# A fused transformer block on one core: the tokens between two networks normalised and transposed in halves, the first chunk's values and phases written ahead of the scores

## The chip, the cores and the metric

The kernel runs on one core of a Trainium2 chip. The metric is the device time of the whole program in microseconds, the median of some runs. One execution is also recorded by the hardware profiler; the rows below are of that one.

## What is computed

2048 tokens of 128 numbers pass through three steps, each with a residual: half of a mixture of 8 experts (each token goes to its best expert), an attention that is a running sum over the tokens, and the same experts again. Each step works on layer-normalised tokens.

```
x = x + 0.5 * ffn(layernorm(x))
x = x + attn(layernorm(x))
x = x + 0.5 * ffn(layernorm(x))

attn:  z      = causal_conv4(x @ in_proj_w) + conv_b          # 128 values, 128 gates, 32 scores
       p      = exp(clip(score_scale * z[scores], -20, 20))   # one for each of 32 heads
       p_w    = p * time_weight
       phi    = x_val * theta                                 # 4 angles for each value
       re, im = cumsum(p_w * poly * cos(phi)), cumsum(p_w * poly * sin(phi))
       den    = cumsum(p_w)
       y      = rmsnorm([re, im] / den) @ [W_re; W_im] * silu(z[gates]) @ out_proj_w
```

## The kernel before

**Tiles and chunks.** The tokens are 16 tiles of 128 rows, `xr[:, n, :]`, in 4 groups of 4 tiles. A group is also a chunk of 512 tokens in attention. For matmuls the tokens are needed transposed, `xT` (128 features by 3 + 2048 tokens; three columns of zeros stand ahead for the convolution).

**Order.** There is no scheduler. Each engine runs the list that is written in its block (`block.tensor`, `block.vector`, `block.scalar`, `block.gpsimd`, `block.sync`), strictly in that order, and waits where the code says `wait_ge(semaphore, count)`. So what is written ahead on an engine delays all that follows it.

**Around the change.** Steps are numbered by q: q = NG + g is group g (NG = 4) of the tokens between the first network and attention. Scattered rows of the network come back through memory into `xr`, in four loads with semaphores `s_x1[g]`.

- `norm(1)` on VectorE: statistics of 16 tiles (`row_stats`, L1135), small operations on 16 columns (`moments`, L1142 to L1148), a reciprocal; ScalarE takes the root (`roots(1)`, L581), VectorE the shifts (L1164, semaphore `rstd_ready`). Then the tokens are normalised into `xn`: ten tiles on VectorE (L1154), six on ScalarE (`normalise(1)`, L537).
- `keep_warm(20)` on TensorE (L794): 20 matmuls whose result nobody reads, once the first load has come.
- `turn(q)` (L804): four transposes of a group, in order q = 4 to 7, into four banks. `to_free(q)` copies a bank into `xT`: groups 0 and 1 on ScalarE (L570), groups 2 and 3 on VectorE (L1438).
- `scores()` (L906, L907) needs all of `xT` and writes `p_x` and `p_y`; `score_copy()` on ScalarE takes them to `zs` (L641, L642); `score_weights()` on VectorE does the convolution and the clip into `sx` (L1316 to L1319); `score_exp()` on ScalarE is the Exp (L646); `time_weights()` on VectorE makes `pw` (L1324).
- `project_values(c)` (L917): four taps of the convolution, each a matmul of 512 tokens, into `p_a` (c even) or `p_d` (c odd). `values(c)` on ScalarE gives `val` (L636). `first_phases(m0)` gives two of the four angles of chunk 0, `ub`, straight from `p_a` (L665). `first_reduce(m)` on VectorE takes whole turns off (L1344, L1345). `cosine(0, h)` on ScalarE (L674, L676) needs two reduced angles.
- `project_gates(0)` (L924) is cut in two, and between the halves stands `weights(0)` (L937), which spreads `pw` over the features into `p_c`. It waits for `pw_ready`. `envelope(0)` on VectorE (L1363) needs it, and GpSimd's polynomial `ga` (L466, L467).
- ScalarE holds one table of functions at a time. One-column activations into `spare` bring the next one in ahead of its use: Sqrt (L721), Exp (L726), and Silu with Sin (`gate_table`, L551).

A word on the rows of a profile: a float matmul of one instruction shows as two in the trace, so four taps are x8.

Of the kernel before, what the change touches and what calls it, by code (L numbers as in the profile page):

```python
# [24 lines left out]
ALU = mybir.AluOpType  # L25
ACT = mybir.ActivationFunctionType
# [5 lines left out]
NT = L // P  # L32
# [45 lines left out]
def build(nc, x, gate_w, gate_b, w1, b1, w2, b2, in_w, conv_w, conv_b, theta, score_par, deriv,  # L78
          norm_scale, w_reim, out_w, out):
    with ExitStack() as ctx:  # L80
# [293 lines left out]
        def _(pool):  # L374
# [121 lines left out]
            def normalise_group(g):  # L496

                pool.wait_ge(rstd_ready, 3)
# [29 lines left out]
        def _(act):  # L528
            def normalise(f):

                act.wait_ge(rstd_ready, f + 1)
                if f:
                    act.wait_ge(xt_done, NG)
                    act.wait_ge(s_pairs, 16 * 2 * NG)
                for g in range(NG):
# [17 lines left out]
            def group_roots(i, at):  # L553

                act.wait_ge(var_ready, 2 + i + 1)
                nc.scalar.activation(ln[:, 6, at], ln[:, 7, at], ACT.Sqrt).then_inc(sd_ready, 1)

            def normalise_group(g):

                act.wait_ge(rstd_ready, 3 + g // 2)  # L560
# [17 lines left out]
            def roots(f):  # L578

                act.wait_ge(var_ready, f + 1)  # L580
                nc.scalar.activation(ln[:, 6, :], ln[:, 7, :], ACT.Sqrt).then_inc(sd_ready, 1)  # L581
# [12 lines left out]
            roots(0)  # L594
            normalise(0)
# [126 lines left out]
            roots(1)  # L722
            normalise(1)
            to_free(NG)
            to_free(NG + 1)
            nc.scalar.activation(spare[:, 0:1], ones_b[:, 0:1], ACT.Exp)  # L726
            score_copy()
            values(0)
            first_phases(0)
            score_exp()  # L730
            first_phases(2)
# [55 lines left out]
        def _(pe):  # L787
# [122 lines left out]
            def project_values(c):  # L910
# [5 lines left out]
                for j in range(CK):  # L916
                    last = mm(p_val[c % 2][:, :], cw_sb[:, j, 0:D], xT[:, CH * c + j:CH * c + j + CH], start=(j == 0), stop=(j == CK - 1))  # L917
                last.then_inc(zv_done, 1)
# [190 lines left out]
        def _(dve):  # L1109
# [47 lines left out]
            def norm(f):  # L1157

                row_stats(0, NT, (s_x, s_x1)[f])
                moments(0, NT, ln[:, 5, :])  # L1160
                v.reciprocal(ln[:, 7, :], ln[:, 5, :]).then_inc(var_ready, 1)
                dve.wait_ge(sd_ready, f + 1)

                stt(ln[:, 3, :], ln[:, 4, :], -1.0, ln[:, 6, :], ALU.mult, ALU.mult).then_inc(rstd_ready, 1)  # L1164
                if f:
                    dve.wait_ge(xt_done, NG)
                    dve.wait_ge(s_pairs, 16 * 2 * NG)
                for g in range(NG):
                    normalise(NG * f + g, GT * g, ln[:, 6, :], GT * g)
# [240 lines left out]
            def shifts(i, n0, nt):  # L1410
                at = slice(n0, n0 + nt)
                dve.wait_ge(sd_ready, 2 + i + 1)
# [27 lines left out]
            norm(0)  # L1440
# [99 lines left out]
```

## Time and profile before

| what | value |
|---|---|
| median of 3 runs | 261.66 us (259.01 to 262.5) |
| time of the profiled execution | 262.29 us |
| its span on the core | 260.2 us |
| mean granted TensorE clock | 0.915 |
| TensorE busy | 224.5 us, 86% |
| VectorE busy | 200.2 us, 77% |
| ScalarE busy | 124.6 us, 48% |
| GpSimd busy | 128.7 us, 49% |

The span is from the first to the last instruction of the core; 2.1 us lie around it. The first network ends at about 80 us, attention lasts from about 92 to 177, the second network from 200 to the end. Busy shares are means over stages that differ much; what bounds a stage is read from that stage. Fillers count as busy on TensorE.

### The profile page before, as it was taken

To read this page: it belongs to the slowest core of one execution; us is meant where nothing else is said; L and a number is where in the kernel's file an instruction comes from.
4 is the path that set the end of the run, shared out by engine and by line. 5 is a ranking of instruction groups with operands and counts; after the bars stand their busy time and mean duration, and the time that the engine had idled before them with its cause. 6 is when DMAs were issued, how large, how long until landed. Compare 5 with 4: busy or idle time off the path is not lost.

```text
span 260.2 us, 4360 instructions
## 1 busy us (share of the span) xinstructions
PE 224.5 (86%) x1327; PEld 154.6 (59%) x1327; DVE 200.2 (77%) x567; ACT 124.6 (48%) x192; POOL 128.7 (49%) x145
## 2 busy tenths in 40 slices
PE   3959399999980989999999999997969799999940
PEld 1514199999980354343344353584844599999940
DVE  3959468999986868989999899777158278999840
ACT  2500234445323267999999797515200444453300
POOL 8372777155552003477989885004003777255560
PEclk9988979999996599999999999997559899999995
DMA  6799733110113200000000000003700333101010
GB/s 183 216 361 384 271 103 99 45 35 30 42 41 105 77 3 0 0 0 0 0 3 0 0 0 3 3 0 109 216 0 0 102 103 102 32 31 43 32 40 10
DMA packets 19349, 18.36 MB, mean 71 GB/s; under 512 B 2944, under 2 KB 16512, under 8 KB 19200
## 3 DMA queue, kind: packets, MB, share of 16 engines
q1 hardware_dynamic: 16768, 11.80, 14.5%
q0 software_dynamic: 2560, 6.30, 7.8%
q8 instruction: 11, 0.18, 0.3%
q14 instruction: 10, 0.08, 0.1%
HBM read 11.80 MB, written 6.29 MB: 70 GB/s over the span
## 4 chain that ended last, share of the span: by engine, by line
PE 66%; SPq 7%; DVE 7%; DMA 7%; issue 6%; POOL 3%; ACT 0%; POOLq 0%; DVEq 0%; ACTq 0%
PE p_a L868 8%; PE p_b L868 8%; PE p_y L877 7%; PE p_m L877 6%; PE p_x L985 6%; PE p_y L985 6%; PE p_b L924 5%; PE p_b L794 3%; DMA rows<-pairs,tok_i 3%; PE p_a L917 3%; PE p_a L826 3%; SPq L362 2%; POOL out_x L446 2%; SPq L348 2%; PE p_c L937 2%
## 5 line engine op out<-in xcount | busy, mean ns | idle before, releaser
L614 ACT COPY w_now<-w_sb 128x644 f32 x46 | 33.4, 731 | 24.3 <-DVE rows L1244 12.6
L440 POOL DMA_INDIRECT rows<-pairs,tok_i x32 | 32.7, 1022 | 16.8 <-issue 9.2
L794 PE MATMUL p_b<-ones_b 128*128 128x512 bf16 x101 | 31.4, 477 | 10.6 <-DMA xr<-x_rows 6.7
L1235 DVE TENSOR_SCALAR hT<-p_a,w_now 128x128 f32<-128x128 f32 x96 | 27.0, 344 | 12.1 <-PE p_a L868 11.5
L794 PEld LDWEIGHTS p_b<-ones_b 128*128 128x128 bf16 x101 | 11.7, 120 | 26.7 <-issue 14.2
L877 PE MATMUL p_y<-w_sb,hT 128*128 x192 | 26.3, 282 | 0.9 <-DVE hT L1235 0.9
L868 PE MATMUL p_a<-imb,w_now 128*128 x192 | 26.7, 284 | 0.1
L1235 DVE TENSOR_SCALAR hT<-p_b,w_now 128x128 f32<-128x128 f32 x88 | 24.8, 344 | 2.1 <-PE p_b L868 1.5
L868 PE MATMUL p_b<-imb,w_now 128*128 x176 | 25.0, 288 | 0.0
L877 PEld LDWEIGHTS p_y<-w_sb,hT 128*128 128x128 f32 x192 | 24.2, 198 | 1.3 <-issue 1.3
L868 PEld LDWEIGHTS p_a<-imb,w_now 128*128 128x128 f32 x192 | 24.1, 197 | 0.8 <-issue 0.5
L446 POOL DMA_INDIRECT x_rows<-rows,tok_i x16 | 15.7, 984 | 17.5 <-DVE rows L1252 17.2
L446 POOL DMA_INDIRECT out_x<-rows,tok_i x16 | 15.8, 984 | 16.9 <-DVE rows L1252 16.6
L877 PE MATMUL p_m<-w_sb,hT 128*128 x176 | 23.3, 276 | 0.0
L868 PEld LDWEIGHTS p_b<-imb,w_now 128*128 128x128 f32 x176 | 23.0, 204 | 0.2
L877 PEld LDWEIGHTS p_m<-w_sb,hT 128*128 128x128 f32 x176 | 21.4, 192 | 0.0
L477 POOL TENSOR_TENSOR imb<-rows,w_now 128x2048 f32<-128x2048 f32 x4 | 18.6, 4640 | 2.6 <-DVE cs L1352 1.6
L466 POOL TENSOR_SCALAR ga<-val,dmix 128x512 f32<-128x512 f32 x4 | 4.1, 1015 | 25.0 <-ACT val L636 25.0
L1244 DVE SCALAR_TENSOR_TENSOR rows<-w_now,maskh,rows 128x128 f32 x46 | 15.7, 342 | 0.0
L985 PE MATMUL p_x<-num,wbd_sb 128*128 128x512 f32 x32 | 15.6, 610 | 0.0
L1387 DVE TENSOR_TENSOR_SCAN num<-imb,num,p_t 128x512 f32<-128x512 f32 x12 | 14.4, 1260 | 1.1 <-POOL imb L477 1.1
L985 PE MATMUL p_y<-num,wbd_sb 128*128 128x512 f32 x32 | 15.1, 604 | 0.0
(250 smaller groups left out, 419.9 us busy)
## 6 DMA issues: line engine op xcount, KB each, us to landing
w_sb<-in_w SPq DMA_DIRECT2D x2, 2048.0 KB, 8.9
pairs<-xn SPq DMA_DIRECT2D x8, 256.0 KB, 3.8
pairs<-xr SPq DMA_DIRECT2D x8, 256.0 KB, 3.9
xr<-in_x SPq DMA_DIRECT2D x4, 256.0 KB, 3.7
xr<-x_rows SPq DMA_DIRECT2D x4, 256.0 KB, 3.7
cw_sb<-in_conv_w SPq DMA_DIRECT2D x1, 512.0 KB, 4.0
w_sb<-in_b SPq DMA_DIRECT2D x1, 512.0 KB, 8.9
rows<-pairs,tok_i POOLq DMA_INDIRECT x32, 2.8
```

The source lines that it names most:

```text
L440: g_.indirect_dma_start(out=rows[:, b, :, :].rearrange("p i d -> p (i d)"), out_offset=None, in_=pairs[:, :], in_offset=bass.IndirectOffse ...
L446: g_.indirect_dma_start(out=dst[:, :], out_offset=bass.IndirectOffsetOnAxis(ap=tok_i[:, b:b + 1], axis=0), in_=rows[:, b, 1, :], in_offset ...
L477: return g_.tensor_tensor(dst, src, g_of(c).rearrange("p (a m) -> p a m", a=1).broadcast_to(list(dst.shape)), ALU.mult)
L614: nc.scalar.copy(w1_now[:, i % 3, :], w1_sb[:, bass.ds(e, 1), :].rearrange("p a h -> p (a h)")).then_inc(w1_ready, 1)
L794: mm(p_b[:, :], ones_b[:, :], ones, start=True, stop=True)
L868: last = mm(p_h[i % 2][:, P * j:P * (j + 1)], w1_now[:, i % 3, P * j:P * (j + 1)], xsT[:, bass.ds(b, 1), :].rearrange("p a n -> p (a n)"), ...
L877: last = mm(p_ys[i % 2][:, 0:P], hT[:, i % 2, P * j:P * (j + 1)], w2_sb[:, bass.ds(e, 1), j, :].rearrange("p a d -> p (a d)"), start=(j == ...
L924: last = mm(p_b[:, :], cw_sb[:, j, D:2 * D], xT[:, CH * c + j:CH * c + j + CH], start=(j == 0), stop=(j == CK - 1))
L985: return mm(p_hd[c % 2][:, :], wbd_sb[:, i, :, :].rearrange("p k h -> p (k h)"), num[:, i, :], start=(i == 0), stop=(i == 2 * M - 1))
L1235: last = ts(hT[:, i % 2, P * j:P * (j + 1)], p_h[i % 2][:, P * j:P * (j + 1)], w1_now[:, i % 3, HID + j:HID + j + 1], 0.0, ALU.add, ALU.max)
L1244: stt(x, w1_now[:, i % 3, HID + HC:WID], maskh[:, i:i + 1], x, ALU.mult, ALU.add).then_inc(xb_ready, 1)
L1387: v.tensor_tensor_scan(num[:, M + m, :], imb[:, m, :], unread[:, :], num[:, M + m, CH - 1:CH] if c else 0.0, ALU.add, ALU.bypass).then_inc ...
```

## The change

1. `norm(1)` becomes `norm_half(0)` and `norm_half(1)`. Each does the statistics, the small operations and the root for two groups and normalises them. ScalarE's `roots` and `normalise` are cut the same way, with its copies of groups 0 and 1 between the halves. The counts of `var_ready`, `sd_ready` and `rstd_ready` that later steps wait for go up by one.
2. TensorE transposes groups 0 and 1, multiplies the values of chunk 0, transposes groups 2 and 3, does two of four taps of chunk 1's values, then the scores, then the other two taps.
3. ScalarE takes `values(0)` and `first_phases(0)` ahead of the Exp table and of `score_copy()`, and `first_phases(2)` behind that table and ahead of `score_copy()`.
4. VectorE does `first_reduce(0)` and `first_reduce(1)` ahead of `score_weights()`, and `first_reduce(2)` ahead of `time_weights()`.

```diff
@@ ScalarE
-            roots(1)
-            normalise(1)
+            roots(2, slice(0, 2 * GT))
+            normalise(0, 2, 2)
             to_free(NG)
             to_free(NG + 1)
-            nc.scalar.activation(spare[:, 0:1], ones_b[:, 0:1], ACT.Exp)
-            score_copy()
+            roots(3, slice(2 * GT, NT))
+            normalise(2, 2, 3)
             values(0)
             first_phases(0)
+            nc.scalar.activation(spare[:, 0:1], ones_b[:, 0:1], ACT.Exp)
+            first_phases(2)
+            score_copy()
             score_exp()
-            first_phases(2)
             gate_table()
@@ TensorE
-            def project_values(c):
+            def project_values(c, taps=range(CK)):
...
-                for j in range(CK):
+                for j in taps:
...
-                last.then_inc(zv_done, 1)
+                if CK - 1 in taps:
+                    last.then_inc(zv_done, 1)
...
             turn(NG)
             turn(NG + 1)
+            pe.wait_ge(wz_ready, 1)
+            pe.wait_ge(wbd_ready, 2 * M)
+            xT_wait(NG)
+            project_values(0)
             turn(NG + 2)
             turn(NG + 3)
-            pe.wait_ge(wz_ready, 1)
-            pe.wait_ge(wbd_ready, 2 * M)
             xT_wait(NG + 1)
+            project_values(1, (0, 1))
             xT_wait(2 * NG - 1)
             scores()
-            project_values(0)
-            project_values(1)
+            project_values(1, (2, 3))
             project_gates(0, (0, 1))
             weights(0)
@@ VectorE
+            def norm_half(h):
+
+                at = slice(2 * GT * h, 2 * GT * (h + 1))
+                row_stats(2 * GT * h, 2 * GT, s_x1)
+                moments(2 * GT * h, 2 * GT, ln[:, 5, at])
+                v.reciprocal(ln[:, 7, at], ln[:, 5, at]).then_inc(var_ready, 1)
+                dve.wait_ge(sd_ready, 2 + h)
+                stt(ln[:, 3, at], ln[:, 4, at], -1.0, ln[:, 6, at], ALU.mult, ALU.mult).then_inc(rstd_ready, 1)
+                if h == 0:
+                    dve.wait_ge(xt_done, NG)
+                    dve.wait_ge(s_pairs, 16 * 2 * NG)
+                for g in (2 * h, 2 * h + 1):
+                    normalise(NG + g, GT * g, ln[:, 6, :], GT * g)
...
-            norm(1)
+            norm_half(0)
+            norm_half(1)
             to_free(NG + 2)
             to_free(NG + 3)
-            score_weights()
             first_reduce(0)
             first_reduce(1)
+            score_weights()
+            first_reduce(2)
             time_weights()
-            first_reduce(2)
             first_reduce(3)
             envelope(0)
```

**Where instructions stand.** The lists below are the programs' own order on an engine. TensorE before, from the last of the four pairs of score matmuls to the spread of the weights (`p_c<-sx`):

```order
L906 MATMUL p_x<-xT,inw_sb 32x512
L907 MATMUL p_y<-xT,inw_sb 32x3
L917 MATMUL p_a<-xT,cw_sb 128x512 x4
L917 MATMUL p_d<-xT,cw_sb 128x512 x4
L924 MATMUL p_b<-xT,cw_sb 128x512 x2
L937 MATMUL p_c<-sx,expand 128x512
L924 MATMUL p_b<-xT,cw_sb 128x512 x2
```

TensorE now, at the transposes, with the first two taps of chunk 1 (`p_d`) and the first pair of scores:

```order
L806 MATMUL p_d<-ident,xn 128x128 x4
L919 MATMUL p_a<-xT,cw_sb 128x512 x4
L806 MATMUL p_c<-ident,xn 128x128 x4
L806 MATMUL p_b<-ident,xn 128x128 x4
L919 MATMUL p_d<-xT,cw_sb 128x512 x2
L908 MATMUL p_x<-xT,inw_sb 32x512
L909 MATMUL p_y<-xT,inw_sb 32x3
```

and from the last pair of scores to the spread:

```order
L908 MATMUL p_x<-xT,inw_sb 32x512
L909 MATMUL p_y<-xT,inw_sb 32x3
L919 MATMUL p_d<-xT,cw_sb 128x512 x2
L927 MATMUL p_b<-xT,cw_sb 128x512 x2
L940 MATMUL p_c<-sx,expand 128x512
L927 MATMUL p_b<-xT,cw_sb 128x512 x2
```

The values of chunk 0 (`p_a`) moved ahead of two groups of transposes, and the scores from ahead of all values into the middle of chunk 1's.

ScalarE before, from the copies of the transposed tokens to the load ahead of the cosine:

```order
L570 COPY xT<-p_t 128x512
L570 COPY xT<-p_d 128x512
L726 ACT_TABLE_LOAD
L726 ACTIVATE spare<-ones_b 128x1
L641 COPY zs<-p_y 128x3
L642 COPY zs<-p_x 128x512
L636 ACTIVATE val<-p_a,cbv_sb 128x512
L665 ACTIVATE ub<-p_a,thb_sb,th_sb 128x512 x2
L646 ACTIVATE sx<-sx 128x512
L665 ACTIVATE ub<-p_a,thb_sb,th_sb 128x512 x2
L551 ACT_TABLE_LOAD
```

ScalarE now, from the same copies to the same load:

```order
L570 COPY xT<-p_d 128x512
L581 ACTIVATE ln<-ln 128x8
L537 ACTIVATE xn<-xr,ln 128x128 x3
L636 ACTIVATE val<-p_a,cbv_sb 128x512
L665 ACTIVATE ub<-p_a,thb_sb,th_sb 128x512 x2
L730 ACT_TABLE_LOAD
L730 ACTIVATE spare<-ones_b 128x1
L665 ACTIVATE ub<-p_a,thb_sb,th_sb 128x512 x2
L641 COPY zs<-p_y 128x3
L642 COPY zs<-p_x 128x512
L646 ACTIVATE sx<-sx 128x512
L551 ACT_TABLE_LOAD
```

The copy of the scores (`zs`) moved behind `val`, all four angles (`ub`) and the Exp table; the Exp itself (`sx`) now stands right behind it, and right ahead of the next load.

VectorE before, from its copies of the transposed tokens to the third reduction:

```order
L1438 COPY xT<-p_c 128x512
L1438 COPY xT<-p_b 128x512
L1316 TENSOR_SCALAR sx<-zs,sp_sb 128x512
L1318 SCALAR_TENSOR_TENSOR sx<-zs,sp_sb,sx 128x512 x3
L1319 TENSOR_SCALAR sx<-sx 128x512
L1344 TENSOR_SCALAR vb<-ub 128x512
L1345 TENSOR_TENSOR vb<-vb,ub 128x512
L1344 TENSOR_SCALAR vb<-ub 128x512
L1345 TENSOR_TENSOR vb<-vb,ub 128x512
L1324 TENSOR_TENSOR sx<-sx,tw 128x512
L1344 TENSOR_SCALAR vb<-ub 128x512
L1345 TENSOR_TENSOR vb<-vb,ub 128x512
```

VectorE now, the same stretch:

```order
L1454 COPY xT<-p_c 128x512
L1454 COPY xT<-p_b 128x512
L1360 TENSOR_SCALAR vb<-ub 128x512
L1361 TENSOR_TENSOR vb<-vb,ub 128x512
L1360 TENSOR_SCALAR vb<-ub 128x512
L1361 TENSOR_TENSOR vb<-vb,ub 128x512
L1332 TENSOR_SCALAR sx<-zs,sp_sb 128x512
L1334 SCALAR_TENSOR_TENSOR sx<-zs,sp_sb,sx 128x512 x3
L1335 TENSOR_SCALAR sx<-sx 128x512
L1360 TENSOR_SCALAR vb<-ub 128x512
L1361 TENSOR_TENSOR vb<-vb,ub 128x512
L1340 TENSOR_TENSOR sx<-sx,tw 128x512
```

The work on `sx` moved behind two reductions (pairs into `vb`), and a third reduction between it and the product with `tw`.

## Rows read from the trace of the kernel before

**Rows 1.** Stretch and length, then busy us of PE, PEld, DVE, ACT, POOL.

```profile
100.00:128.00 28.00, 27.88 (x65) 11.35 (x64) 26.36 (x29) 27.73 (x31) 18.50 (x13) 1.00 0.00 0
```

**Rows 2.** Shares of the chain that ended last, by engine.

```profile
PE 66%; SPq 7%; DVE 7%; DMA 7%; issue 6%; POOL 3%; ACT 0%; POOLq 0%; DVEq 0%; ACTq 0%
```

**Rows 3.** TensorE in order of time: start, us, engine, line, operation.

```profile
84.37 7.13 PE L794 MATMUL p_b<-ones_b 128*128 128x512 bf16 x20 [6.71 <-DMA xr<-x_rows]
91.34 0.60 PE L804 MATMUL p_t<-ident,xn 128*128 128x128 f32 x4
91.78 0.60 PE L804 MATMUL p_d<-ident,xn 128*128 128x128 f32 x4
...
94.28 1.09 PE L906 MATMUL p_x<-xT,inw_sb 128*32 128x512 f32 x8 [1.03 <-DVE xT L1438]
...
95.34 3.70 PE L917 MATMUL p_a<-xT,cw_sb 128*128 128x512 f32 x8
...
102.32 1.88 PE L924 MATMUL p_b<-xT,cw_sb 128*128 128x512 f32 x4
104.31 1.12 PE L937 MATMUL p_c<-sx,expand 32*128 32x512 f32 x2
```

**Rows 4.** VectorE in order of time, the same stretch.

```profile
86.46 1.65 DVE L1135 BATCH_NORM_STATS2 st<-xr 128x6 f32<-128x128 f32 x8 [0.39 <-DMA xr<-x_rows]
88.14 0.19 DVE L1142 TENSOR_TENSOR ln<-st 128x16 f32<-128x16 f32 x1
...
89.77 2.65 DVE L1154 TENSOR_SCALAR xn<-xr,ln 128x128 f32<-128x128 f32 x10
...
96.17 0.55 DVE L1316 TENSOR_SCALAR sx<-zs,sp_sb 128x512 f32<-128x512 f32 x1 [2.03 <-ACT zs L642]
...
99.11 0.43 DVE L1319 TENSOR_SCALAR sx<-sx 128x512 f32<-128x512 f32 x1
...
100.96 1.64 DVE L1345 TENSOR_TENSOR vb<-vb,ub 128x512 f32<-128x512 f32 x1
...
103.58 0.68 DVE L1324 TENSOR_TENSOR sx<-sx,tw 128x512 f32<-128x512 f32 x1
...
106.31 0.74 DVE L1363 SCALAR_TENSOR_TENSOR w_now<-ga,dmix,p_c 128x512 f32<-128x512 f32 x1
```

**Rows 5.** ScalarE in order of time, the same stretch.

```profile
92.67 0.58 ACT L570 COPY xT<-p_d 128x512 f32<-128x512 f32 x1
...
95.54 0.59 ACT L642 COPY zs<-p_x 128x512 f32<-128x512 f32 x1
99.08 0.69 ACT L636 ACTIVATE val<-p_a,cbv_sb 128x512 f32<-128x512 f32 x1 [2.95 <-PE p_a L917]
99.67 1.44 ACT L665 ACTIVATE ub<-p_a,thb_sb,th_sb 128x512 f32<-128x512 f32 x2
100.99 0.63 ACT L646 ACTIVATE sx<-sx 128x512 f32<-128x512 f32 x1
...
102.98 1.28 ACT L551 ACT_TABLE_LOAD   x1
...
104.38 1.04 ACT L674 ACTIVATE cs<-vb 128x1024 f32<-128x1024 f32 x1
```

**Rows 6.** GpSimd in order of time, the same stretch.

```profile
100.73 1.32 POOL L467 TENSOR_TENSOR ga<-ga,val 128x512 f32<-128x512 f32 x1
```

**Rows 7.** Busy times as in rows 1; behind POOL the granted clock (PEclk).

```profile
15.60:17.90 2.30, 0.06 (x2) 0.02 (x2) 1.98 (x6) 0.00 (x0) 1.89 (x7) 1.00 1.12 332
18.00:20.00 2.00, 2.00 (x7) 0.70 (x6) 1.62 (x6) 0.00 (x0) 1.30 (x5) 0.52 1.15 340
20.00:22.00 2.00, 2.00 (x7) 0.67 (x6) 1.93 (x5) 0.51 (x1) 1.24 (x2) 0.63 1.15 346
79.50:80.00 0.50, 0.00 (x0) 0.00 (x0) 0.47 (x3) 0.00 (x0) 0.50 (x1) 0.52 0.11 33
184.00:186.00 2.00, 2.00 (x8) 1.36 (x7) 0.00 (x0) 0.00 (x0) 0.00 (x0) 0.50 0.83 241
```

More of the change, by code:

```diff
@@ L496, in normalise_group @@
             def normalise_group(g):
-                pool.wait_ge(rstd_ready, 3)
+                pool.wait_ge(rstd_ready, 4)
                 pool.wait_ge(xt_done, 2 * NG)
@@ L528, in _, with normalise @@
         def _(act):
-            def normalise(f):
-                act.wait_ge(rstd_ready, f + 1)
-                if f:
+            def normalise(n0, nt, count):
+                act.wait_ge(rstd_ready, count)
+                if count == 2:
                     act.wait_ge(xt_done, NG)
                     act.wait_ge(s_pairs, 16 * 2 * NG)
-                for g in range(NG):
+                for g in range(n0, n0 + nt):
                     for n in range(GT * g + V_TILES[g], GT * (g + 1)):
@@ L553, in group_roots @@
             def group_roots(i, at):
-                act.wait_ge(var_ready, 2 + i + 1)
+                act.wait_ge(var_ready, 3 + i + 1)
                 nc.scalar.activation(ln[:, 6, at], ln[:, 7, at], ACT.Sqrt).then_inc(sd_ready, 1)
             def normalise_group(g):
-                act.wait_ge(rstd_ready, 3 + g // 2)
+                act.wait_ge(rstd_ready, 4 + g // 2)
                 act.wait_ge(xt_done, 2 * NG)
@@ L576, in tokens_in_block, with roots @@
                 nc.scalar.activation(in_blk[:, :, 1, :], in_blk[:, :, 2, :], ACT.Identity, scale=tok_no[:, 0:1]).then_inc(in_blk_ready, 1)
-            def roots(f):
-                act.wait_ge(var_ready, f + 1)
-                nc.scalar.activation(ln[:, 6, :], ln[:, 7, :], ACT.Sqrt).then_inc(sd_ready, 1)
+            def roots(count, at):
+                act.wait_ge(var_ready, count)
+                nc.scalar.activation(ln[:, 6, at], ln[:, 7, at], ACT.Sqrt).then_inc(sd_ready, 1)
             def time_weights():
@@ L593, in _ @@
             nc.scalar.activation(spare[:, 0:1], ones_b[:, 0:1], ACT.Sqrt)
-            roots(0)
-            normalise(0)
+            roots(1, slice(0, NT))
+            normalise(0, NG, 1)
             to_free(0)
@@ L1155, in normalise, with norm_first @@
                        ALU.subtract, ALU.mult).then_inc(xn_ready, 1)
-            def norm(f):
-                row_stats(0, NT, (s_x, s_x1)[f])
+            def norm_first():
+                row_stats(0, NT, s_x)
                 moments(0, NT, ln[:, 5, :])
                 v.reciprocal(ln[:, 7, :], ln[:, 5, :]).then_inc(var_ready, 1)
-                dve.wait_ge(sd_ready, f + 1)
+                dve.wait_ge(sd_ready, 1)
                 stt(ln[:, 3, :], ln[:, 4, :], -1.0, ln[:, 6, :], ALU.mult, ALU.mult).then_inc(rstd_ready, 1)
-                if f:
+                for g in range(NG):
+                    normalise(g, GT * g, ln[:, 6, :], GT * g)
+            def norm_half(h):
[6 more added lines that the diff above has]
+                if h == 0:
                     dve.wait_ge(xt_done, NG)
                     dve.wait_ge(s_pairs, 16 * 2 * NG)
-                for g in range(NG):
-                    normalise(NG * f + g, GT * g, ln[:, 6, :], GT * g)
+                for g in (2 * h, 2 * h + 1):
+                    normalise(NG + g, GT * g, ln[:, 6, :], GT * g)
             def route(f):
@@ L1411, in shifts @@
                 at = slice(n0, n0 + nt)
-                dve.wait_ge(sd_ready, 2 + i + 1)
+                dve.wait_ge(sd_ready, 3 + i + 1)
                 stt(ln[:, 3, at], ln[:, 4, at], -1.0, ln[:, 6, at], ALU.mult, ALU.mult).then_inc(rstd_ready, 1)
@@ L1438, in to_free @@
                 v.tensor_copy(xT[:, PAD + CH * g:PAD + CH * (g + 1)], p_turned(q)[:, :]).then_inc(xTv_ready, 1)
-            norm(0)
+            norm_first()
             to_free(2)
```

## The prediction

> **What bounds the kernel now.** The first two views to read are the shares of the chain and the table of busy time by stretch. From 100 to 128 us TensorE is busy 27.88 of 28 us, ScalarE 27.73 and VectorE 26.36 [rows 1]: in attention no engine has room to take back a delay, and the chain that ended last is TensorE for 66% of the span [rows 2]. So whatever the change does ahead of that stretch is handed on to the end almost whole. The place to study is therefore the 20 us between the first expert network and the point from which attention runs full.
>
> The next view is TensorE in order of time [rows 3]. At 84.37 it starts 20 filler matmuls, and they keep it until 91.34, though the normalised tokens come earlier: VectorE starts to write them at 89.77 [rows 4]. Then come four transposes of a group (0.44 us from one group to the next), 1.03 us idle until the last copy of the transposed tokens, the scores at 94.28, values of chunks 0 and 1 from 95.34 to 102.32 (6.98 us, so 3.49 for a chunk and 1.75 for half its taps), the first half of the gates, and at 104.31 the spread of the weights. That last one waits for `pw`, which needs the whole way of the scores: scores, `zs`, `sx`, Exp, product with `tw`.
>
> The last two are VectorE and ScalarE in order of time [rows 4, 5]. ScalarE copies the scores at 95.54, VectorE works on `sx` from 96.17 to 99.54 (99.11 plus 0.43) while TensorE still multiplies the values. **The way of the scores is hidden**: it uses time in which VectorE and ScalarE wait for the values anyway (ScalarE waits 2.95 us before 99.08). From 99.08 ScalarE never stops: values, two phases, Exp, two phases, table load, cosine at 104.38.
>
> **The halves of the norm.** Times are those of the profiled execution (span 260.2 us, its own time 262.29 us). The half-width chain needs, by the full-width rows, half of 16 statistics (1.65 for 8), the small operations (1.63 from 88.14 to 89.77) and 5 of the 10 normalisations (0.27 each): the first half is ready at about 89.1, under the filler, which I cost at nothing; without that cover it would save about 2 us. The second half follows on VectorE: 89.1 + 1.65 + 1.4 gives variances at about 92. But ScalarE now stands in its queue at the copies of groups 0 and 1, until about 93.0, then takes the root; the tokens are ready at about 94.6. TensorE is then in the values of chunk 0, so this also costs nothing. The second chain of small operations (eight rows, about 1.6 us) lies in time in which VectorE waited before. No DMA and no instruction of GpSimd or SyncE moves; only counts that they wait for change.
>
> **TensorE's new order.** The transpose of group 0 ends at 91.94, its copy takes 0.58 [rows 5], and with 0.05 and 0.14 us of handing over the values of chunk 0 start at **92.7**, 2.6 us sooner than 95.34. They end at 96.2; two groups of transposes give 97.1; half of chunk 1's values 98.85 (the copies of groups 2 and 3, about 0.6 us each, fit in there); the scores (1.06 us, from 94.28 to 95.34) 99.9; the other half 101.65; the first half of the gates 103.4. So TensorE reaches its wait for `pw` 0.65 us earlier than before (102.32 against 101.65). That is the whole gain: the 1.03 us idle is gone, and 0.5 of a new wait stands in its place.
>
> **The way of the scores in the new order.** Here every step is an engine that must do something else first.
> ScalarE: values at 96.4 instead of 99.08 (2.64 sooner), two phases until 98.5, then the load of the Exp table, 1.28, which lay in idle time before and is now in the row: 99.8. A small activation and two phases end at 101.3, and then `zs` until **101.9**. Before it was 96.13: 5.8 us later.
> VectorE: the copies end at 98.2; two reductions follow. The first product meets GpSimd's on `ga` as before [rows 4, 6]: 1.64 us where a product of the same shape takes 0.68 at 103.58, ending 0.55 after GpSimd's 102.05. GpSimd comes 2.64 sooner, so the first two reductions end by 101.0. VectorE then waits 0.9 us for `zs`; whether the meeting costs 0 or 0.95 therefore changes nothing. `sx` takes 3.37 us (96.17 to 99.54): **105.3**.
> ScalarE waits from 101.9 until then, 3.4 us, Exp until 106.0, table load 1.28, small activation, cosine at **107.4**. Before 104.38: 3.0 later.
> VectorE: before, the product with `tw` and two reductions took 2.73 us (103.58 to 106.31), so 1.06 each for a reduction when the product is 0.6 to 0.7. Reduction 2 lasts until 106.3, the product until 107.0: that is `pw`. TensorE's spread starts at **107.04** instead of 104.31: **2.7 later**, after an idle time of 3.6 us. Reduction 3 and the envelope follow: 108.2 instead of 106.31.
>
> So the three engines enter the full stretch 2.7 (TensorE), 3.0 (ScalarE) and about 2.5 (VectorE, at its product with the cosine, which waits for ScalarE) late. TensorE is the one that sets the end, and it needs nothing of ScalarE within 0.3 us there, so I take 2.7.
>
> **The clock.** TensorE's idle time of 3.6 us is the other term. The rows have two stops of such a kind at full clock. In 15.60 to 17.90 it was busy 0.06 us, and the granted clock was 0.52 over the next 2 us and 0.63 over the 2 after [rows 7]: TensorE ran at 1.2 GHz instead of 2.4 for about 3.4 us. After the first network it stopped at 77.66 (the filler's row at 84.37 has 6.71 us idle before it) and the clock was 0.52 over 79.50 to 80.00 [rows 7], so it was at the lower level within about 2 us. A stop of 3.6 us is longer than it took the clock to fall in either case. The price: 3.4 us at half speed loses 1.7 us of matmuls if it all falls on work, about 0.85 if it begins 1.9 us after the stop and the rest of the stop is part of it, nothing if the clock holds, 3.4 if it stays low for a second time as long. I take 1.3, between the middle two. What follows is full on TensorE, so it is not given back.
> The Trainium skill ("TensorE: Matmul & The Clock Gate", Part 1) has the throttled state as the default, which activity releases. The rows above agree; by this rule a wait put into dense matmuls is paid for twice, which speaks against the change.
>
> **The table load.** The small activation behind the load of 102.98 let the cosine start at 104.38: a switch costs 1.28 us and 0.12 more. The loads are as many as before, one of them moved onto the way to `zs`, and that is in the sum. The Trainium skill ("ScalarE: Activation LUTs", What ACT_TABLE_LOAD costs) puts a drain of about 1.38 us beside the load. By that the way of the scores would be an estimated 1.4 us longer and the change would cost 5.4 us in place of 4.0; the row at 104.38 leaves no room for it.
>
> **The sum.** 2.7 plus 1.3 is **4.0 us**: 262.29 becomes 266.3, and against the median of the runs shown, 261.66 (the profiled execution is 0.63 above it), **265.7**.
>
> **The rivals.**
> 1. *The clock holds* in the stop. For it: the stop is bordered by dense matmuls on both sides, where the two of the trace had lighter work about them. Against it: in both the clock was at the lower level some 2 us after the stop began, and this one is 3.6 us long. It gives 2.7: 264.4.
> 2. *The clock stays low twice as long*, or falls again in the lighter stretch behind attention. For it: behind attention the clock stood at 0.50 over whole stretches though TensorE was busy in them [rows 7]. Against it: that work is of small matmuls, while the full rows of attention are not. 2.7 plus 3.4 gives 6.1: 267.8. This decides once low clock covers more than about 5 us of full work.
> 3. *Not slower*: the values are sooner by 2.6 us, and TensorE passes its wait without one. It needs `zs` before `sx` is wanted: ScalarE would have to copy the scores before 98.3, so that `pw` comes by 103.4. The written order puts that copy behind the scores themselves at 99.9 and behind two phases; against it stands that engines take their queues in order. If some cover that I don't see carries the 2.7, TensorE's lead of 0.65 is left: 261.0. With the whole lead of the values, 2.6, it is 259.1.
> 4. *The change does nothing of what it says*, because the filler holds the transposes at 91.34. That is true of the halves by themselves (0), but the order behind them changes all the same; 261.7.
> The skill's drain is priced at 5.4 above, 267.1; the row at 104.38 leaves it 1 in 100.
>
> **How the numbers follow.** Forecast (fall of the clock, 264.9 to 266.9) 0.47; rival 1 (263.6 to 264.9) 0.26; rival 2 and the drain 0.13; rival 3 0.08; rival 4 0.06. The runs before lie between 259.01 and 262.5, so a median of three may itself be off by 1 us. The range 262.3 to 267.9 takes in the forecast, rival 1, and the near end of rival 2; it leaves out rivals 3 and 4 and the far part of rival 2, under 2 in 10. 2% is 5.2 us, and a measurement of this kernel tells about that from no change: below 256.4 there is next to nothing, 0.02; above 266.9 lie rival 2, the drain and a little of the forecast's edge, 0.18; the rest, 0.80, is within 2%.
>
> **What would show it.** In the profile of the changed kernel: the transposes still begin at 91.3 and the values of chunk 0 at 92.7; ScalarE's `val` at 96.4; `zs` at about 101.9, with ScalarE idle 3.4 us before Exp and VectorE idle 0.9 before `sx`; TensorE idle 3.6 us before the spread of `pw` at 107.0; the granted clock at half in the 3.4 us around it. The span of attention from there on is as long as before, plus the clock's share. The forecast is wrong if VectorE's or GpSimd's work in 97 to 101 is slowed beyond the wait of 0.9 us, if ScalarE's phases run longer beside TensorE's writes, or if the clock keeps full speed; and the sign is wrong only if attention has slack on TensorE that the full rows hide.

## The result and the profile after

| | median | lowest to highest | runs |
|---|---|---|---|
| before | 260.78 us | 258.76 to 262.5 | 6 |
| changed | 266.13 us | 263.95 to 267.67 | 6 |

The ratio is 1.0209, 95% interval 1.0142 to 1.0276: 3.7 to 7.2 us slower. Ratios leave out executions over 1.5% above the fastest of their kernel and medians don't: beside b_halves, b_gates, c_best20 and c_best, below, that is 17 of 29 executions of the kernel before and none or one of theirs, so that these four ratios stand 0.4 to 0.9% above those of the medians, and the traces of after_again and c_best are themselves of executions so left out. The prediction was 265.7 us, 4.0 us slower.

The profiled execution of the changed kernel took 263.95 us (span 261.8), only 1.66 more than that of before. It is the fastest of its six, and why it shows so little comes out at the end of this section.

TensorE of the changed kernel in order of time (start, us, engine, line, operation, idle before and what ended it), to be laid beside [rows 3]:

```profile
85.65 6.00 PE L796 MATMUL p_b<-ones_b 128*128 128x512 bf16 x20 [6.54 <-DMA xr<-x_rows]
91.48 0.60 PE L806 MATMUL p_t<-ident,xn 128*128 128x128 f32 x4
...
92.85 3.67 PE L919 MATMUL p_a<-xT,cw_sb 128*128 128x512 f32 x8 [0.33 <-ACT xT L570]
...
101.92 1.88 PE L927 MATMUL p_b<-xT,cw_sb 128*128 128x512 f32 x4
107.10 1.12 PE L940 MATMUL p_c<-sx,expand 32*128 32x512 f32 x2 [3.30 <-DVE sx L1340]
...
110.70 4.56 PE L919 MATMUL p_a<-xT,cw_sb 128*128 128x512 f32 x8
...
179.65 1.03 PE L796 MATMUL p_b<-ones_b 128*128 128x512 bf16 x4
...
191.25 1.95 PE L828 MATMUL p_a<-gw_sb,xT 128*128 128x8 f32 x16
```

The loads of the tokens came 1.28 us later here (85.65 against 84.37), but the fillers took 6.00 us in place of 7.13, so the transposes start at 91.48 against 91.34. From there both kernels can be read on one clock. The values of chunk 0 start at 92.85 (predicted 92.7, before 95.34), the gates at 101.92, and then TensorE is idle **3.30 us** (3.6 predicted, as it came 0.3 later to the gates' end) until the spread of `pw` at **107.10** (predicted 107.04, before 104.31). The values of chunk 2 take 4.56 us where four taps take 3.67 ahead of the wait.

ScalarE of the changed kernel, beside [rows 5]:

```profile
96.56 0.69 ACT L636 ACTIVATE val<-p_a,cbv_sb 128x512 f32<-128x512 f32 x1 [1.76 <-PE p_a L919]
...
98.60 1.28 ACT L730 ACT_TABLE_LOAD   x1
99.90 0.20 ACT L730 ACTIVATE spare<-ones_b 128x1 f32<-128x1 bf16 x1
...
101.37 0.60 ACT L642 COPY zs<-p_x 128x512 f32<-128x512 f32 x1
105.42 0.63 ACT L646 ACTIVATE sx<-sx 128x512 f32<-128x512 f32 x1 [3.44 <-DVE sx L1335]
...
107.47 1.04 ACT L674 ACTIVATE cs<-vb 128x1024 f32<-128x1024 f32 x1
```

VectorE of the changed kernel, beside [rows 4]:

```profile
98.65 1.65 DVE L1361 TENSOR_TENSOR vb<-vb,ub 128x512 f32<-128x512 f32 x1
...
102.01 0.55 DVE L1332 TENSOR_SCALAR sx<-zs,sp_sb 128x512 f32<-128x512 f32 x1 [0.64 <-ACT zs L642]
...
106.36 0.68 DVE L1340 TENSOR_TENSOR sx<-sx,tw 128x512 f32<-128x512 f32 x1
...
109.72 1.23 DVE L1368 TENSOR_TENSOR cs<-cs,w_now 128x1024 f32<-128x1024 f32 x1 [0.65 <-ACT cs L676]
```

The times stand within 0.3 us of the prediction's: `val` at 96.56, the load of the Exp table at 98.60, `zs` until 101.97, ScalarE's 3.44 us of waiting for `sx`, the cosine at 107.47. VectorE's first product meets GpSimd's again (1.65 us), and its wait for `zs` is 0.64 where 0.9 was forecast. The new way of the scores can be read down these two lists.

The granted clock of the changed kernel in three stretches (busy us of PE, PEld, DVE, ACT, POOL, then the clock):

```profile
108.00:110.00 2.00, 2.00 (x5) 0.86 (x5) 1.13 (x3) 1.97 (x3) 0.00 (x0) 0.80 0.00 0
110.00:112.00 2.00, 2.00 (x4) 0.86 (x3) 1.97 (x2) 1.97 (x3) 1.55 (x2) 0.50 0.00 0
112.00:114.00 2.00, 2.00 (x5) 0.87 (x4) 2.00 (x3) 2.00 (x3) 0.94 (x1) 0.84 0.00 0
```

TensorE's wait is followed by a fall to the lower level, 1.2 GHz: 0.80, 0.50 and 0.84 are together 3.4 us of it, and there is matmul work in all of them.

For the end of attention take the four fillers behind the last outputs, 179.65 here. TensorE of the kernel before, with the same fillers and a later set of 16 small matmuls, the logits of the second network:

```profile
175.16 1.03 PE L794 MATMUL p_b<-ones_b 128*128 128x512 bf16 x4
...
186.76 3.59 PE L826 MATMUL p_a<-gw_sb,xT 128*128 128x8 f32 x16
```

The fillers are 4.49 us later now. Less 0.14 at the transposes it is 4.35: **2.65 of a later `pw` and 1.70 of the clock**. Then the execution shown gets 2.9 us back, and that is luck: the second set of logits ran at 2.4 GHz and took 1.95 us, where in the trace of before it ran at 1.2 GHz and took 3.59, and the second network had less of the lower clock too. Both kernels spread by 3 to 4 us from run to run; that this is mostly such luck of the clock is likely by these rows, and not shown.

### The profile page after: what moved, and what is told of

It reads as the page before. It is cut to its first block, busy times and chain, and to the rows that moved or that the text cites. A ratio compares the mean times of both kernels' runs of the same rounds, so it can differ in the third digit from the quotient of the medians.

```text
span 261.8 us, 4369 instructions
## 1 busy us (share of the span) xinstructions
PE 222.8 (85%) x1327; PEld 152.1 (58%) x1327; DVE 201.3 (77%) x576; ACT 124.9 (48%) x193; POOL 129.4 (49%) x145
## 4 chain that ended last, share of the span: by engine, by line
PE 64%; DVE 9%; DMA 8%; issue 5%; SPq 4%; POOL 4%; ACT 3%; POOLq 0%; DVEq 0%; ACTq 0%
PE p_a L870 8%; PE p_b L870 7%; PE p_y L879 7%; PE p_m L879 6%; PE p_x L988 6%; PE p_y L988 5%; PE p_b L927 5%; DMA rows<-pairs,tok_i 3%; PE p_a L919 3%; PE p_b L796 3%; SPq L362 2%; POOL out_x L446 2%; PE p_a L828 2%; PE p_c L940 2%; DMA pairs<-xr 2%
## 5 line engine op out<-in xcount | busy, mean ns | idle before, releaser
L440 POOL DMA_INDIRECT rows<-pairs,tok_i x32 | 33.5, 1047 | 17.1 <-issue 9.2
L796 PE MATMUL p_b<-ones_b 128*128 128x512 bf16 x101 | 30.5, 466 | 10.4 <-DMA xr<-x_rows 6.5
L870 PE MATMUL p_b<-imb,w_now 128*128 x176 | 24.3, 283 | 0.0
L870 PEld LDWEIGHTS p_b<-imb,w_now 128*128 128x128 f32 x176 | 22.2, 198 | 0.2
L466 POOL TENSOR_SCALAR ga<-val,dmix 128x512 f32<-128x512 f32 x4 | 3.5, 880 | 26.4 <-ACT val L636 26.4
L477 POOL TENSOR_TENSOR cs<-cs,w_now 128x1024 f32<-128x1024 f32 x6 | 14.1, 2365 | 3.4 <-ACT cs L676 3.4
L927 PE MATMUL p_b<-xT,cw_sb 128*128 128x512 f32 x32 | 15.5, 624 | 0.0
```

Of the source, the lines that this page charges most:

```text
L440: g_.indirect_dma_start(out=rows[:, b, :, :].rearrange("p i d -> p (i d)"), out_offset=None, in_=pairs[:, :], in_offset=bass.IndirectOffse ...
L477: return g_.tensor_tensor(dst, src, g_of(c).rearrange("p (a m) -> p a m", a=1).broadcast_to(list(dst.shape)), ALU.mult)
L796: mm(p_b[:, :], ones_b[:, :], ones, start=True, stop=True)
L870: last = mm(p_h[i % 2][:, P * j:P * (j + 1)], w1_now[:, i % 3, P * j:P * (j + 1)], xsT[:, bass.ds(b, 1), :].rearrange("p a n -> p (a n)"), ...
L927: last = mm(p_b[:, :], cw_sb[:, j, D:2 * D], xT[:, CH * c + j:CH * c + j + CH], start=(j == 0), stop=(j == CK - 1))
```

## The experiments

Each was compared with the kernel before on the same chip in five rounds; the medians stand beside each other in the table. For each trace two distances are read: **A**, from the first transpose to the spread of `pw` (the way to `pw`), and **B**, from there to the fillers behind attention (the rest of attention on TensorE).

| kernel | A | B | A + B against before | median, that of before beside it | ratio, 95% interval |
|---|---|---|---|---|---|
| before | 12.97 | 70.85 | | | |
| changed | 15.62 | 72.55 | +4.35 | 266.13, 260.78 | 1.0209 (1.0142 to 1.0276) |
| after_again | 15.61 | 74.19 | +5.98 | 265.66, 260.04 | 1.0162 (1.0098 to 1.0226) |
| a_fill | 15.61 | 70.85 | +2.64 | 262.53, 260.04 | 1.0102 (1.0065 to 1.0139) |
| a_gates | 15.61 | 70.26 | +2.05 | 261.84, 260.04 | 1.0067 (1.0025 to 1.0109) |
| a_table | 15.62 | 73.60 | +5.40 | 266.02, 260.04 | 1.0199 (1.0148 to 1.0251) |
| b_halves | 17.94 | 70.85 | +4.97 | 264.48, 260.56 | 1.0211 (1.0130 to 1.0292) |
| b_gates | 14.50 | 69.42 | +0.10 | 260.83, 260.56 | 1.0055 (1.0021 to 1.0089) |
| c_best20 | 14.54 | 70.30 | +1.02 | 260.39, 260.56 | 1.0035 (0.9991 to 1.0080) |
| c_best | 14.56 | 70.28 | +1.02 | 260.09, 260.56 | 1.0069 (1.0015 to 1.0122) |
| n_after | 12.24 | 70.85 | -0.73 | 259.64, 260.36 | 0.9979 (0.9940 to 1.0018) |
| n_before | 13.48 | 70.85 | +0.51 | 260.02, 260.36 | 1.0006 (0.9968 to 1.0044) |
| b_fill14 | 13.77 | 70.85 | +0.80 | 260.32, 260.36 | 0.9944 (0.9884 to 1.0004) |

B is 70.85 to the hundredth in six kernels. Wherever the gates stand as before and the clock holds, TensorE sets the length of attention behind `pw`: in these six ScalarE's cosine starts from 0.87 us before the spread (n_after) to 0.37 behind it (a_fill), and B doesn't move. They don't show what a cosine later than that against the spread would do; a_gates below does, with the gates elsewhere.

A depends on one thing more. Where the norm has its full width and the fillers end early, the transposes start early and then wait for the norm. In n_before and b_fill14 they start 6.12 and 5.82 us behind the load of the tokens, in the trace of before 6.97, and so their A is 0.51 and 0.80 longer though the end, counted from the load, is 0.34 and 0.35 sooner.

### The changed kernel again

> The changed kernel once more, beside the next three on the same chip. The prediction's theory (2.7 us of a later pw on TensorE, and the clock's share of 1.3 to 1.7) expects 4 to 4.5 us above the kernel before, ratio 1.015 to 1.017; the first runs had 1.021.

Median 265.66 us, 262.35 to 266.87. A is the same, B is 1.64 more than in the first trace. TensorE of this run, around the wait:

```profile
107.14 2.07 PE L940 MATMUL p_c<-sx,expand 32*128 32x512 f32 x2 [3.29 <-DVE sx L1340]
...
181.33 1.03 PE L796 MATMUL p_b<-ones_b 128*128 128x512 bf16 x4
```

The granted clock of this run:

```profile
106.00:108.00 2.00, 0.86 (x1) 0.50 (x2) 1.97 (x4) 1.97 (x4) 0.00 (x0) 0.79 0.00 0
...
112.00:114.00 2.00, 2.00 (x4) 0.87 (x3) 2.00 (x3) 1.47 (x3) 1.30 (x2) 0.50 0.00 0
```

It fell as the wait ended (0.8 us of 106 to 108 are low) and stayed low until 114, 6.8 us in all, twice as long as in the first trace. The cost is 3.34 us in place of 1.70. It is the same program with the same wait; the size of the clock's share differs between executions (a_table, below, has 2.75). The ratio, 1.0162, is in what I expected; the medians lie 5.6 us apart and this trace 6.0, which is more.

### The wait filled

```diff
             project_gates(0, (0, 1))
+            keep_warm(15, p_m)
             weights(0)
```

> Changed kernel with 15 filler matmuls into a bank that is free then, between the first half of the gates and the spread of pw; they end about when pw comes. If the fall of the clock is a cost of its own (1.7 us in the profile of after: values of chunk 2 in 4.56 us in place of 3.60, and the gates before them), the time is 1.3 to 1.7 us below the changed kernel, the clock is 1.00 from 108 to 113, and the lag against before is 2.8 at the values of chunk 2. If the fall costs nothing because ScalarE, 3.1 us late, sets the end anyway, the time is that of the changed kernel within 0.5.

Median 262.53 us, 3.1 below the changed kernel beside it, where I expected 1.3 to 1.7. TensorE of this run:

```profile
104.09 3.40 PE L796 MATMUL p_m<-ones_b 128*128 128x512 bf16 x15
107.54 1.12 PE L940 MATMUL p_c<-sx,expand 32*128 32x512 f32 x2
...
110.42 3.60 PE L919 MATMUL p_a<-xT,cw_sb 128*128 128x512 f32 x8
...
178.39 1.03 PE L796 MATMUL p_b<-ones_b 128*128 128x512 bf16 x4
```

No idle time stands before 107.54 (the fillers end there), four taps at 110.42 take 3.60, and B is that of before. `pw` comes exactly as late. The later `pw` by itself costs 2.65 us and the clock is a cost of its own on top: the ratio of 1.0102 is 2.65 of 260 us (1.7 to 3.6 by its interval). The rival that ScalarE, three microseconds late, sets the end anyway is out; with the clock held, TensorE's 2.65 is all there is. The clock's share came out larger than expected once more: 3.1 us between the medians.

### More work ahead of the wait

```diff
-            project_gates(0, (0, 1))
+            project_gates(0)
             weights(0)
-            project_gates(0, (2, 3))
```

> Changed kernel with the whole of the first gates ahead of the spread of pw, so that TensorE's wait is 1.5 us in place of 3.3. Theory: TensorE sets the end and comes only 1.0 us late out of it, and the clock holds; then attention ends 1 to 2 us later than before, and the time is 2.5 to 3.5 below the changed kernel. Rival: ScalarE and VectorE, both still about 3 us late at the cosine, take over as the bound; then only the clock's share of 1.3 to 1.7 is regained, and attention ends 2.8 to 3.1 later than before.

Median 261.84 us, 3.8 below the changed kernel, where I expected 2.5 to 3.5. TensorE of this run:

```profile
107.25 1.12 PE L940 MATMUL p_c<-sx,expand 32*128 32x512 f32 x2 [1.58 <-DVE sx L1339]
108.30 3.70 PE L919 MATMUL p_a<-xT,cw_sb 128*128 128x512 f32 x8
...
177.51 1.03 PE L796 MATMUL p_b<-ones_b 128*128 128x512 bf16 x4
```

The wait is 1.58 us, and the clock stayed up. But half the gates, 1.8 us of work, went ahead of the spread, and B shrank only by 0.59. Here the rival has its share: counted from the transposes, TensorE comes out 0.8 late (at the values of chunk 2), ScalarE's cosine 2.9 and VectorE's product with it 2.4, and the end is 2.05 later, at the upper edge of what I expected. In the three kernels of this kind (a_gates, c_best20, c_best) the cosine comes 15.98, 14.91 and 14.92 us behind the first transpose and the end follows it by 69.89, 69.93 and 69.92: the end moves with the cosine, so it is ScalarE's side that sets it there. By an estimate from these, a_fill, with its cosine at 15.98 and its end at 86.46, had some 0.6 us of room towards ScalarE.

The same edit on the kernel before:

> The kernel before with the whole first gates ahead of the spread of pw: a control for a_gates. Theory: before, pw is ready at 104.27 and TensorE reaches the spread at 104.05; with the whole gates it reaches it at 105.8, the envelope follows at 107 in place of 106.31 and nothing waits for it on TensorE, so within 0.7 us of before. If the place of the gates were by itself worth the 3.8 us that a_gates regained, it would be clearly faster than before.

Median 260.83 us, with 260.56 for the kernel before on that chip. A is 1.53 longer, B 1.43 shorter: the place of the gates is worth nothing where there is no wait. The ratio, 1.0055 (1.4 us), is above that and above the 0.7 us that I expected; it is one of the four that lie above the medians' (1.0010). So a_gates was gained by filling a wait.

### The table and the work on `sx` sooner

```diff
+            nc.scalar.activation(spare[:, 0:1], ones_b[:, 0:1], ACT.Exp)
             values(0)
             first_phases(0)
-            nc.scalar.activation(spare[:, 0:1], ones_b[:, 0:1], ACT.Exp)
             first_phases(2)
...
             first_reduce(0)
-            first_reduce(1)
             score_weights()
+            first_reduce(1)
             first_reduce(2)
             time_weights()
```

> Changed kernel with the Exp table loaded ahead of the values of chunk 0, where ScalarE is idle for 1.8 us, and the work on sx ahead of the second reduction. Theory, that the way of the scores sets pw: zs ends 1.1 sooner, pw and the cosine come 1.0 to 1.15 sooner, the lag is 1.8 at TensorE's spread, and the time is 1 us below the changed kernel (up to 1.7 more where the clock doesn't fall in a wait of 2.2 us). Rival, that the new order of TensorE costs by itself: no difference.

Median 266.02 us: nothing gained, which is what the rival has too, but the expectation had a hole in it. VectorE of this run:

```profile
100.80 0.55 DVE L1332 TENSOR_SCALAR sx<-zs,sp_sb 128x512 f32<-128x512 f32 x1 [0.65 <-ACT zs L642]
...
105.15 0.42 DVE L1360 TENSOR_SCALAR vb<-ub 128x512 f32<-128x512 f32 x1
...
106.21 0.69 DVE L1340 TENSOR_TENSOR sx<-sx,tw 128x512 f32<-128x512 f32 x1
```

and its ScalarE:

```profile
106.25 1.04 ACT L674 ACTIVATE cs<-vb 128x1024 f32<-128x1024 f32 x1
```

`zs`, `sx` and ScalarE's cosine came 1.2 us sooner (106.25 against 107.47), 1.1 counted from the transposes. But I had moved a reduction behind `sx`, and `tw`'s product queues behind it and the next one: `pw` came at the same time, and A is 15.62 again, so the theory was not tested as I had meant it. The trace still says something: the clock fell 1.2 us before the wait ended (105 to 106 is at 0.88), was at 0.50 until 112 and up again at 112.6, 6.8 us in all, so 5.6 us of low clock fell on work, half of which, 2.8, is all of what B has above 70.85 (2.75). ScalarE 1.1 us sooner with `pw` as late shortens attention by nothing that can be seen. The rival, that TensorE's new order costs by itself, is settled by n_after below.

### The halves alone

```diff
             turn(NG + 1)
...
-            project_values(0)
             turn(NG + 2)
             turn(NG + 3)
...
-            project_values(1, (0, 1))
...
             scores()
-            project_values(1, (2, 3))
+            project_values(0)
+            project_values(1)
```

ScalarE and VectorE are put back as before in the same way; the norm stays in halves.

> The kernel before with the norm in halves alone; the orders of scores, values and phases are those of before. Theory: the second half stands behind ScalarE's copies of groups 0 and 1 and is ready at about 94.8 on the clock of the changed profile, where the last group was ready at 92.4 before; with nothing of the values between the transposes the scores and all behind them come about 2.4 us later, pw about 2.4 later, ratio 1.009, and up to 1.7 us more where the clock falls. Rival, that the halves cost nothing because fillers cover them: ratio 1.000.

Median 264.48 us, 3.9 above the kernel before on that chip. TensorE of this run:

```profile
90.35 0.60 PE L806 MATMUL p_t<-ident,xn 128*128 128x128 f32 x4
...
92.99 0.86 PE L806 MATMUL p_c<-ident,xn 128*128 128x128 f32 x4 [1.60 <-DVE xn L1158]
...
95.35 1.96 PE L908 MATMUL p_x<-xT,inw_sb 128*32 128x512 f32 x8 [0.88 <-DVE xT L1453]
...
97.29 5.72 PE L919 MATMUL p_a<-xT,cw_sb 128*128 128x512 f32 x8
...
108.29 1.12 PE L940 MATMUL p_c<-sx,expand 32*128 32x512 f32 x2
...
179.14 1.03 PE L796 MATMUL p_b<-ones_b 128*128 128x512 bf16 x4
```

and what the root of the second half (L581) waited for, VectorE's last small operation and ScalarE's last copy:

```profile
91.94 0.20 DVE L1177 RECIPROCAL ln<-ln 128x8 f32<-128x8 f32 x1
```

```profile
91.47 0.59 ACT L570 COPY xT<-p_d 128x512 f32<-128x512 f32 x1
92.18 0.21 ACT L581 ACTIVATE ln<-ln 128x8 f32<-128x8 f32 x1
```

The second half of the tokens comes late: 1.60 us idle at the third group, 0.88 at the scores. The expectation put this down to the root's place behind ScalarE's two copies. But the copies end at 92.06 and VectorE's variances at 92.14, just ahead of the root, so here it is the second chain of small operations on VectorE that comes last, with the copies 0.1 us ahead of it. The clock fell as the second idle time began (94 to 95 is at 0.78), and chunk 0's values took 5.72 in place of 3.70.

The 4.97 in the table is in part that the fillers ended early here (transposes 5.96 us behind the load). Counted from the load the scores start 1.05 later than before and attention ends 3.96 later, so waiting has 1.05 of it and the clock 2.9; I had expected 2.4 of waiting and at most 1.7 of clock. In the change itself the values of chunk 0 lie between the groups and hide the late second half, as the prediction had it. With fillers as slow as in the trace of before the halves gain nothing there either, and alone they lose. Where the fillers end sooner, they have a small gain: the kernel before then waits for its norm, as n_before and b_fill14 do, and the changed kernel doesn't.

### All of it mended

Table first, whole gates, and on VectorE one reduction, `sx`, one reduction, the product with `tw`, and the rest:

```diff
             first_reduce(0)
-            first_reduce(1)
             score_weights()
+            first_reduce(1)
+            time_weights()
             first_reduce(2)
-            time_weights()
```

> The changed kernel with all of the wait mended: Exp table ahead of the values, sx ahead of the second reduction, the product with tw ahead of the third, whole gates ahead of the spread. Theory: pw at about 105.8 as TensorE reaches it, so no wait and a full clock; the cosine still comes 1.9 later than before, VectorE's product with it 1.6 later. TensorE has some 1 us of room towards them, so 0.5 to 1.5 above before, ratio 1.002 to 1.006, and under a_gates by 0.3 to 1. If the values of chunk 0, 2.6 us earlier, are worth anything by themselves, it shows here: below before.

Median 260.39 us. With 14 fillers ahead of the transposes in place of 20:

> The same with 14 filler matmuls in place of 20 ahead of the transposes. Theory: the first half of the tokens is ready 3.5 us behind the load, the 20 fillers end 5.8 to 7.1 behind it, 14 end at about 5.6 to 5.9; the transposes start up to 1.2 us earlier and everything of attention with them, ratio 0.999 to 1.003. Rival: with fewer fillers the clock is still low at the transposes or the values, and what is gained is lost there.

Median 260.09 us. TensorE of the two runs, first with 20 fillers, then with 14:

```profile
91.81 0.60 PE L806 MATMUL p_t<-ident,xn 128*128 128x128 f32 x4
...
106.35 1.12 PE L940 MATMUL p_c<-sx,expand 32*128 32x512 f32 x2 [0.52 <-DVE sx L1339]
...
176.65 1.03 PE L796 MATMUL p_b<-ones_b 128*128 128x512 bf16 x4
```

```profile
85.08 5.56 PE L796 MATMUL p_b<-ones_b 128*128 128x512 bf16 x14 [6.79 <-DMA xr<-x_rows]
...
105.04 1.12 PE L940 MATMUL p_c<-sx,expand 32*128 32x512 f32 x2 [0.52 <-DVE sx L1339]
...
175.32 1.03 PE L796 MATMUL p_b<-ones_b 128*128 128x512 bf16 x4
```

With 20 fillers the wait is down to 0.52 us, as good as gone, and the end is 1.02 late, as ScalarE's cosine is 1.9 late against the transposes. With 14 fillers, from the load (85.08) to the end of attention (175.32) it is 90.24 against 90.79 before. That is 0.55 us, and the whole time doesn't show it: neither is faster than before. The ratio of c_best20, 1.0035, is in the expected range; that of c_best, 1.0069 (1.0015 to 1.0122), is above it, while its median is 0.5 us below that of before, so the times leave open on which side of before it lies.

And the control, 14 fillers in the kernel before:

> The kernel before with 14 filler matmuls in place of 20 ahead of the transposes, the control for c_best. The fillers then end up to 1.2 us sooner, but the norm at full width has its last tile only at 92.4, just ahead of the last group's transposes at 92.65: 0 to 0.3 us gained, ratio 0.999 to 1.002. If it gains a full 1 us the filler was the bound by itself, and the halves are not needed to use it.

```profile
84.37 4.93 PE L794 MATMUL p_b<-ones_b 128*128 128x512 bf16 x14 [6.44 <-DMA xr<-x_rows]
90.19 0.95 PE L804 MATMUL p_t<-ident,xn 128*128 128x128 f32 x4 [0.89 <-DVE xn L1154]
...
93.93 1.09 PE L906 MATMUL p_x<-xT,inw_sb 128*32 128x512 f32 x8 [0.87 <-DVE xT L1438]
...
174.81 1.03 PE L794 MATMUL p_b<-ones_b 128*128 128x512 bf16 x4
```

Median 260.32 us. The fillers ended at 89.3, and then TensorE waited 0.89 for the norm. The scores start 9.56 behind the load in place of 9.91: 0.35 gained in this trace, and no difference that the times can tell. Counted from the load its attention ends at 90.44, so of c_best's 0.55 us the shorter filler alone has 0.35.

### Without the way of the scores

```diff
-                tt(pw[:, :], sx[:, :], tw[:, :], ALU.mult).then_inc(pw_ready, 1)
+                tt(pw[:, :], tw[:, :], tw[:, :], ALU.mult).then_inc(pw_ready, 1)
```

with `score_copy`, `score_weights` and `score_exp` left out.

> The changed kernel without the way of the scores: ScalarE's copy and Exp of the scores and VectorE's convolution on them are left out, and pw is the square of tw (the output is another one). Theory: pw is there before TensorE asks, there is no wait and no fall of the clock; what the early values are worth is all that stays: TensorE 0.65 us ahead of the kernel before, ScalarE's cosine at about 102.8 against 104.38. Ratio to before 0.993 to 0.998. If the loss lay in the new order of TensorE or in the norm's halves, it would still be 1.01 or more.

> The kernel before with the same left out, as the control for n_after: the way of the scores is hidden there, so pw comes as before and only ScalarE's Exp (0.5 us) is saved ahead of the cosine. Ratio 0.997 to 1.000, and n_after lies 0.5 to 1.5 us below it.

Medians 259.64 and 260.02 us. TensorE of the changed kernel so cut:

```profile
91.62 0.60 PE L804 MATMUL p_t<-ident,xn 128*128 128x128 f32 x4
...
103.86 1.12 PE L938 MATMUL p_c<-sx,expand 32*128 32x512 f32 x2
...
174.71 1.03 PE L794 MATMUL p_b<-ones_b 128*128 128x512 bf16 x4
```

The spread has no idle time before it and comes 0.73 us sooner than before counted from the transposes, and B is 70.85. That is what the values 2.6 us sooner are worth when nothing is lost by them; neither TensorE's new order nor the halves cost anything without the way of the scores. Against its own control it is 0.4 us in the medians, under what can be told apart and just below the 0.5 to 1.5 that I expected.

## Why the prediction was right, and where it was off

**The time and its sign** were right: 265.7 forecast, 266.13 measured, slower. That the two are within 0.4 us is partly luck. The change was forecast at 4.0 us and measured at 5.35 between the medians (3.7 to 7.2 by the ratio), and the forecast started from 261.66, the median of three runs, where six have 260.78: a base too high by 0.9 made up for most of a term that was too small.

**The way to `pw`** was right within 0.3 us at each step. 2.7 us was predicted; A grew by 2.65, and a_fill, which leaves only this term, measured a ratio of 1.0102. What made it possible is that every engine runs its written order, so that the new times could be put together from the old rows.

**TensorE as the bound** was right: B of 70.85 in six kernels, a_fill among them. It needs one limit: once TensorE is less late than the others by about 2 us (a_gates, c_best20), they hold it up, and about 0.9 us of what is won for it is lost again (B of 70.26 and 70.30, against 69.42 in b_gates).

**The norm's halves at no cost** was right, and for the reason given: b_halves takes the cover away and pays 4 us counted from the load, of which the clock has the larger part. The prediction named ScalarE's copies as what makes the second half late; in b_halves VectorE's own chain ended 0.1 us behind them (92.14 against 92.06), so without the copies it would be as late.

**The clock's share was mis-sized.** The forecast took 1.3 us; the first trace of the changed kernel has 1.70, a_table with the same wait 2.75 (B less 70.85), 2.2 in the mean, and after_again 3.34, 2.6 with it. So the sum is 4.9 to 5.25, against 5.35 between the medians. The bounds of 0.85 and 1.7 came from one low stretch of 3.4 us in the trace of before; low for twice as long was held for a rival at 0.13 with small matmuls as its condition. Two of three traces had it (a_table and after_again), with dense float matmuls, so that condition was wrong. The trace of before had a sign of it that I didn't read: behind its other stop the clock was at 0.50 from 79.5 until 89.8, with 5.4 us of the fillers in it, which is why [rows 3] has 20 of them in 7.13 us where a_fill has 15 in 3.40. The reason that I gave for a shorter loss, that some of the low stretch would lie in the wait, held only in small part: 1.2 of 6.8 us in a_table, nothing in after_again, and in the first trace the clock fell 2 us after the wait had ended.
The Trainium skill ("TensorE: Matmul & The Clock Gate", Part 1) has the throttle as the default that activity releases, and the traces agree in this: after a wait of 3.3 us the clock was at 0.50 in all three traces that have it, and with the wait filled (a_fill) four taps took their full-speed 3.60 us. The same part of that page has the point at which the clock comes up vary from run to run. The traces agree: behind the load the fillers ran 5.4 us at the lower clock in before and 3.1 in the changed kernel.

**The table load without a drain** was right. In the changed kernel the load starts at 98.60, its activation at 99.90 and the next phases overlap that; `zs` came at the predicted time. The Trainium skill ("ScalarE: Activation LUTs", What ACT_TABLE_LOAD costs) would add about 1.38 us there; the rows decide, and they have 1.30 from the start of the load to the next operation.

**Rival 3, not slower,** failed by its own condition: `zs` came at 101.97 and not by 98.3. The lead of 0.65 was real: TensorE came to the gates 0.54 sooner in the changed kernel, counted from the transposes, and in n_after, without the scores, to the spread 0.73 sooner.

## What to carry to other kernels

Before a step is moved ahead, look at what the steps behind it were hidden under: here the scores used time in which all waited for the values, and with the values first, their long way over three engines lay open. Work out each engine's new times from the rows of the old trace, in the written order; it was right to 0.3 us over 15. A new wait of TensorE in a dense stretch is to be counted as itself and the lower clock behind it (1.7 to 3.3 us here for a wait of 3.3), and fillers in it gave the second part back. A forecast of a difference is to be checked as a difference: one that starts from a few runs can meet the measured time while its terms are off.

## What the runs showed of the hardware

A wait of 3.3 us amid dense float matmuls cost about as much again in clock: 1.70 and 2.75 us, and 3.34 in after_again, with up to 6.8 us at 1.2 GHz, twice the low stretch that I had read from the trace of before. Shorter waits are not safe and not always punished: 1.58 us in a_gates left the clock up, while in b_halves the clock fell 1.6 us behind a wait of 1.60, with two groups of transposes between and a second wait of 0.88 just begun. The same 20 fillers ahead of the transposes took 7.13 us in one trace and 6.00 in another, as the clock rose 5.4 or 3.1 us after they had started, which hid a difference of 1.28 us in when the loads landed.
